# Embedding bags and MLP on one core: gathered rows added side by side, table pieces loaded in two paced halves

**Profiler page.** The page is one execution under the profiler, slowest core; times in us unless marked ns, Lnnn a source line. Parts: engine busy times, 40 slices in busy tenths (PEclk is TensorE's granted clock), DMA queues, the critical chain, the costliest instruction groups (busy, mean ns, idle before and its releaser), DMA issues.

```text
span 1349.6 us, 80068 instructions
## 1 busy us (share of the span) xinstructions
PE 1239.1 (92%) x37304; PEld 1068.9 (79%) x37304; DVE 1239.8 (92%) x1716; ACT 1066.3 (79%) x1177; POOL 918.0 (68%) x807
## 2 busy tenths in 40 slices
PE   6899898999999999899898998999989999898998
PEld 2788787888888789788787888888878888787943
DVE  6999998999999999999999999999999999999500
ACT  3789787888888879798897888988879888887801
POOL 4873778777777777777777777777777877730000
PEclk9899999999999999899999999999999999999999
DMA  6232424324243232433324243232432424325020
GB/s 198 64 85 56 107 66 108 89 75 99 53 133 80 72 85 75 105 76 106 85 67 111 69 107 85 75 99 66 120 85 68 93 69 123 86 62 159 6 77 1
DMA packets 60104, 116.11 MB, mean 86 GB/s; under 512 B 19073, under 2 KB 21889, under 8 KB 59776
## 3 DMA queue, kind: packets, MB, share of 16 engines
q1 hardware_dynamic: 34176, 84.73, 21.6%
q0 software_dynamic: 25600, 26.27, 10.6%
HBM read 108.30 MB, written 2.62 MB: 82 GB/s over the span
## 4 chain that ended last, share of the span: by engine, by line
DVE 46%; PE 43%; issue 9%; ACT 1%; DMA 1%; SPq 0%; DVEq 0%
DVE onehots L294 29%; PE ps_pooled L451 27%; PE ps_counts L432 11%; DVE table_rest L309 7%; DVE gathered_sum L317 5%; PE ps_counts L469 4%; DVE table_last_part L311 2%; PE ps_pooled L469 2%; ACT counts L379 1%; DVE lo_twice L279 1%; DVE pooled_stage L329 1%; DMA counts<-d_w1T 1%; DVE gathered_pooled L321 0%; DVE hi_twice L276 0%; DVE quotient L273 0%
## 5 line engine op out<-in xcount | busy, mean ns | idle before, releaser
L379 ACT ACTIVATE counts<-ps_counts 128x980 bf16<-128x980 f32 (+1 forms) x1144 | 1045.5, 984 | 196.1 <-PE ps_counts L432 178.3
L263 POOL DMA_INDIRECT gathered_rows<-tables,gather_row x800 | 917.1, 1146 | 276.1 <-issue 242.9
L451 PE MATMUL ps_pooled<-counts,table_rest 128*64 128x128 bf16 x8624 | 854.2, 223 | 12.6 <-issue 12.4
L451 PE MATMUL ps_pooled<-counts,table_raw 128*64 128x128 bf16 x8624 | 833.3, 223 | 18.7 <-issue 16.1
L451 PE MATMUL ps_pooled<-counts,table_last_part 128*64 128x128 bf16 x8624 | 818.3, 221 | 8.1 <-issue 7.8
L451 PEld LDWEIGHTS ps_pooled<-counts,table_raw 128*64 128x64 bf16 x8624 | 724.0, 111 | 70.1 <-issue 16.9
L451 PEld LDWEIGHTS ps_pooled<-counts,table_rest 128*64 128x64 bf16 x8624 | 744.9, 111 | 14.8 <-issue 14.6
L451 PEld LDWEIGHTS ps_pooled<-counts,table_last_part 128*64 128x64 bf16 x8624 | 740.7, 112 | 13.1 <-issue 12.8
L294 DVE TENSOR_TENSOR onehots<-hi_twice,ramp 128x1280 bf16<-128x1280 bf16 (+1 forms) x616 | 468.7, 761 | 22.7 <-PE ps_counts L432 22.4
L432 PE MATMUL ps_counts<-onehots 50*128 50x98 bf16 x11264 | 374.4, 206 | 55.8 <-DVE onehots L294 27.1
L294 DVE TENSOR_TENSOR onehots<-lo_twice,ramp 128x980 bf16<-128x980 bf16 (+1 forms) x616 | 380.5, 618 | 0.0
(11 more groups left out here) (31 smaller groups left out, 111.9 us busy)
## 6 DMA issues: line engine op xcount, KB each, us to landing
table_raw<-tables SPq DMA_DIRECT2D x88, 448.0 KB
table_raw<-tables SPq DMA_DIRECT2D x44, 416.0 KB
gathered_rows<-tables,gather_row POOLq DMA_INDIRECT x800
table_raw<-tables SPq DMA_DIRECT2D x22, 336.0 KB
index<-bag_index SPq DMA_DIRECT2D x22, 128.0 KB
table_raw<-tables SPq DMA_DIRECT2D x44, 60.0 KB
pooled_spill<-pooled_stage SPq DMA_DIRECT2D x10, 256.0 KB
counts<-pooled_spill SPq DMA_DIRECT2D x1, 2560.0 KB, 10.6
```

What stands on the lines that cost most here:

```text
L263: nc.gpsimd.indirect_dma_start(g_buf[n % NGB][:, s, j, :], None, tables.rearrange("t v e -> (t v) e"), bass.IndirectOffsetOnAxis(g_row[:, ...
L379: nc.scalar.activation(out, src, ACT.Copy).then_inc(counts_ready, 1)
L451: last = nc.tensor.matmul(ps_acc[t % 2][h:h + HALF, k * SLOT:(k + 1) * SLOT], part[x][:, w:w + E], cnt[:, l, :], start=(n < 2), stop=(n >= ...
```

**Old kernel.**

| what | value |
|---|---|
| time, median of three runs | 1349.33 us |
| the profiled execution: its own time, its span | 1351.51 us, 1349.6 us |
| PE busy, DVE busy | 1239.1 us, 1239.8 us (92% each) |
| ACT busy, POOL busy | 1066.3 us, 918.0 us |
| chain that ended last | DVE 46%, PE 43%, issue 9% |
| PE idle before L451 and L432 on issue | 36.4 us, 23.7 us |
| granted clock, 500 to 800 us; 800 to 1100 us | 0.98; 0.99 |
| in the same two stretches of 300 us: DVE busy | 296.28 us; 297.72 us |
| in the same two stretches: PE busy | 280.53 us; 278.05 us |
| output products with weights from table_raw and gathered_rows begin | 1291.11 us |
| DMA of the pooled sums back, 2560 KB | 10.6 us from issue to landing |

**Computes.**

```python
dense_x = mlp(dense_features, d_w1, d_b1, d_w2, d_b2)      # 512 -> 512 -> 64, relu both times
pooled = vmap(lambda tbl, idx: take(tbl, idx, axis=0).sum(axis=1))(emb_tables, sparse_features)
# emb_tables (26, 12500, 64) fp32, sparse_features (26, 512, 50): 50 rows summed per sample and table
features = concatenate([dense_x, pooled as (512, 26*64)], axis=1)
logits = mlp(features, o_w1, o_b1, o_w2, o_b2)             # 1728 -> 512 -> 1
```

**Change tried.** The gathered sets are taken table after table. A set is added to the one before it element by element in g_acc, and only the tenth set of a table is reduced over the five rows. The adds come at slots 2, 4, 6, 8, 10, 13, ... 87. The zeroing of the raw buffers moves to GpSimd, in ten parts. Each piece is loaded in two halves, each after its own count of groups of the table before. The index list of the gather is loaded ahead of the dense inputs, and the first counts stand ahead of and between the products of the first dense layer.

```diff
-    PACE = [NG + NG // 2, 2 * NG, 2 * NG + NG // 2]
+    TAIL = PIECE.index(LAST)
+    PACE = [[16, 22], [28, 34], [40, 46], [54, 56], [58, 60], [61, 63], [64, 66]]
...
-    SUM_AT = ((1, 3), (2, 3))
+    SUM_AT = 3
...
+    SUM_SLOT = [n * 11 // 5 + 2 for n in range(NSUM)]
...
         def loads_until(n):
-            return sum(16 * len(PARTS[x % NC]) for x in range(n % RAW, n + 1, RAW))
+            return sum(2 * 16 * len(PARTS[x % NC]) for x in range(n % RAW, n + 1, RAW))
+
+        def adds_until(n):
+            g, step = divmod(n, NSTEP)
+            return g * (NSTEP - 1) + max(step, 1)
...
-                w = slice(PIECE[c] * E, PIECE[c + 1] * E)
-                if n >= RAW:
-                    wait_used(sp, n - RAW)
-                for p0, p1 in PARTS[c]:
-                    sp.dma_start(raw[n % RAW][p0:p1, 0:w.stop - w.start], rows[p0:p1, w]).then_inc(table_loaded[n % RAW], 16)
+                at, middle, end = PIECE[c] * E, (PIECE[c] + PIECE[c + 1]) // 2 * E, PIECE[c + 1] * E
+                for half, (a, b) in enumerate(((at, middle), (middle, end))):
+                    if t >= 1:
+                        sp.wait_ge(group_ready, (t - 1) * GT + PACE[c][half])
+                    if n >= RAW and half == 0:
+                        wait_used(sp, n - RAW)
+                    for p0, p1 in PARTS[c]:
+                        sp.dma_start(raw[n % RAW][p0:p1, a - at:b - at], rows[p0:p1, a:b]).then_inc(table_loaded[n % RAW], 16)
...
-            sp.wait_ge(tails_zero, 1)
             for c in range(NC):
+                if c == TAIL:
+                    sp.wait_ge(tails_zero, RAW)
                 load_piece(c)
...
-                    if c < RAW - NC:
-                        sp.wait_ge(group_ready, t * GT + PACE[c])
                     load_piece((t + 1) * NC + c)
...
-            sp.wait_ge(g_summed, NSUM)
+            sp.wait_ge(g_added, adds_until(NSUM - 1))
             sp.dma_start(w_b, o_w1T[E + KA * P:, :].rearrange("(k p) n -> p k n", p=P)).then_inc(weights_loaded, 16)
...
+            pool.wait_ge(constants, 3)
+            for n in range(RAW):
+                c = n % NC
+                w = 0 if c >= TAIL else (PIECE[c + 1] - PIECE[c]) * E
+                nc.gpsimd.memset(raw[n][P - 32:P, w:], 0.0).then_inc(tails_zero, 1)
+                pool.wait_ge(tails_zero, n + 1)
...
-            def sum_gathered(n):
-                m, i = divmod(n, 2)
+            def add_gathered(n):
+                g, step = divmod(n, NSTEP)
+                if step == 0:
+                    return
                 dve.wait_ge(gathered[n % NGB], (n // NGB + 1) * (16 * GN))
-                dve.wait_ge(g_added, n + 1)
-                nc.vector.tensor_reduce(g_sum[:, :, :], g_buf[n % NGB][:, :, :, :].rearrange("p s j e -> p s e j"),
-                                        AX.X, ALU.add).then_inc(g_summed, 1)
-                dve.wait_ge(g_summed, n + 1)
-                pooled = g_pool[:, m % (G // 2), :].rearrange("p (s i e) -> p s i e", s=NSLOT, i=2)[:, :, i, :]
-                nc.vector.tensor_tensor(pooled, pooled, g_sum[:, :, :], ALU.add).then_inc(g_added, 1)
+                if step == 1:
+                    dve.wait_ge(gathered[(n - 1) % NGB], ((n - 1) // NGB + 1) * (16 * GN))
+                    if g >= 1:
+                        dve.wait_ge(g_summed, g)
+                    before = g_buf[(n - 1) % NGB]
+                else:
+                    dve.wait_ge(g_added, adds_until(n) - 1)
+                    before = g_acc
+                nc.vector.tensor_tensor(g_acc[:, :, :, :], before[:, :, :, :], g_buf[n % NGB][:, :, :, :], ALU.add
+                                        ).then_inc(g_added, 1)
+                if step == NSTEP - 1:
+                    dve.wait_ge(g_added, adds_until(n))
+                    pooled = g_pool[:, g // 2, :].rearrange("p (s i e) -> p s i e", s=NSLOT, i=2)[:, :, g % 2, :]
+                    nc.vector.tensor_reduce(pooled, g_acc[:, :, :, :].rearrange("p s j e -> p s e j"), AX.X, ALU.add
+                                            ).then_inc(g_summed, 1)
...
-                        if (k, p) in SUM_AT and 1 <= t <= NSUM // 2:
-                            sum_gathered(2 * (t - 1) + SUM_AT.index((k, p)))
+                        if p == SUM_AT and t * NSLOT + k in SUM_SLOT:
+                            add_gathered(SUM_SLOT.index(t * NSLOT + k))
...
-            nc.vector.memset(raw_all[P - 32:P, :], 0.0).then_inc(tails_zero, 1)
-            nc.vector.memset(g_pool[:, :, :], 0.0).then_inc(g_added, 1)
...
             for t in range(T):
                 table(t)
+            for n in range(NSUM):
+                if SUM_SLOT[n] >= T * NSLOT - 1:
+                    add_gathered(n)
...
+            for n in range(4):
+                count_group(0, n)
             pe.wait_ge(layer1_loaded, 2 * 16)
             for m in range(KH):
-                if m == KH - 1:
-                    for n in range(2):
-                        count_group(0, n)
                 if m >= 2:
                     pe.wait_ge(mlp_used, m - 1)
                 product(ps_acc[m % 2][:, :], [(w_d1[:, k, m * P:(m + 1) * P], xT[:, k, :]) for k in range(KD)])
-            for n in range(2, 4):
-                count_group(0, n)
+                for n in range(4 + 2 * m, 6 + 2 * m):
+                    count_group(0, n)
```

More of the change, by code:

```diff
@@ L62, in embedding_bag_mlp_program @@
     GN = NSLOT * GJ
-    NSUM = G * BAG // GJ
+    NSTEP = BAG // GJ
+    NSUM = G * NSTEP
     NGB = 3
+    SUM_SLOT = [n * 11 // 5 + 2 for n in range(NSUM)]
     MAGIC = 1.5 * 2.0 ** 23
     assert BAG % GJ == 0 and BAG <= HALF and ROWS % 2 == 0 and len(PIECE) == NC + 1
-    assert NSLOT * NC % NBUF == 0 and G % 2 == 0 and T % 2 == 0 and NSUM // 2 <= T - 2
+    assert NSLOT * NC % NBUF == 0 and G % 2 == 0 and T % 2 == 0
     ctx = ExitStack()
@@ L109, in embedding_bag_mlp_program @@
         g_buf = [g_rows[:, i * GN * E:(i + 1) * GN * E].rearrange("p (s j e) -> p s j e", s=NSLOT, j=GJ) for i in range(NGB)]
-        g_sum = sb("gathered_sum", [P, NSLOT, E], fp32)
+        g_acc = sb("gathered_added", [P, NSLOT, GJ, E], fp32)
         g_pool = sb("gathered_pooled", [P, G // 2, NSLOT * 2 * E], fp32)
@@ L163, in embedding_bag_mlp_program @@
         gathered = [sem(f"gathered{i}") for i in range(NGB)]
-        g_summed = sem("gathered_rows_summed")
-        g_added = sem("gather_added")
+        g_added = sem("gathered_rows_added")
+        g_summed = sem("gathered_table_summed")
         spilled = sem("spilled")
@@ L208, in _ @@
             load_index(0)
+            sp.dma_start(g_row[:, :], gather_index[:, :]).then_inc(g_idx_loaded, 16)
             with nc.allow_non_contiguous_dma(reason="bias columns, once"):
@@ L211, in _ @@
                     sp.dma_start(dst, src.rearrange("(k p) n -> p k n", p=P)).then_inc(layer1_loaded, 16)
-                sp.dma_start(g_row[:, :], gather_index[:, :]).then_inc(g_idx_loaded, 16)
                 for dst, src in ((w_d2, d_w2T.rearrange("(k p) n -> p k n", p=P)),
@@ L254, in _ @@
                                     base=0, pattern=[[-1, P]], channel_multiplier=1).then_inc(constants, 1)
+            pool.wait_ge(constants, 3)
[4 more added lines that the diff above has]
+                pool.wait_ge(tails_zero, n + 1)
             pool.wait_ge(rows_ready, G)
             for n in range(NSUM):
-                step, g = divmod(n, G)
+                g, step = divmod(n, NSTEP)
                 if n >= NGB:
-                    pool.wait_ge(g_summed, n - NGB + 1)
+                    pool.wait_ge(g_added, adds_until(n - NGB))
                 for x in range(GN):
@@ L391, in half_out @@
                                      ACT.Copy).then_inc(half_ready, 1)
+            for n in range(4):
+                copy_counts(0, n)
             act.wait_ge(dense_loaded, 6 * 16)
             for m in range(KH):
-                if m == KH - 1:
-                    for n in range(2):
-                        copy_counts(0, n)
                 relu(h_d[:, m, :], ps_acc[m % 2][:, :], b_d1[:, m:m + 1], m + 1)
-            for n in range(2, 3 + KH):
+                for n in range(4 + 2 * m, 6 + 2 * m):
+                    copy_counts(0, n)
+            for n in range(4 + 2 * KH, NG):
                 copy_counts(0, n)
             relu(dense_x[:, :], ps_acc[KH % 2][0:E, :], b_d2[:, :], KH + 1)
-            for n in range(3 + KH, NG):
-                copy_counts(0, n)
             for t in range(T):
@@ L461, in transpose_gathered @@
                     pe.wait_ge(constants, 3)
-                    pe.wait_ge(g_added, NSUM + 1)
+                    pe.wait_ge(g_summed, G)
                 for s in range(NSLOT):
@@ L480, in _ @@
                 product(ps_acc[m % 2][:, :], [(w_d1[:, k, m * P:(m + 1) * P], xT[:, k, :]) for k in range(KD)])
-            for n in range(2, 4):
-                count_group(0, n)
+                for n in range(4 + 2 * m, 6 + 2 * m):
+                    count_group(0, n)
```

(2 more changed lines are left out.)

**Forecast.** The prediction took VectorE to set the pace over most of the span, with TensorE about equal after the change: 1349 - 40 (twenty tables) - 4 (start) + 4 (end) = 1309 us, 8 times in 10 between 1293 and 1327 us.

**Effect.** The edit saved 3.7% of the run time.

The changed kernel takes 1300.47 us (median of four runs, 1299.22 to 1302.02) against 1349.05 us (median of four runs) for the kernel before on the same chip. The ratio is 0.9631, 95% interval 0.9599 to 0.9664. The profiled execution has a span of 1299.9 us.

What follows compares the result with a forecast made beforehand.

Steps and rivals of the forecast that it cites:

- the main term: Twenty middle tables: less summing on VectorE shortens each table by 2.0 us, 40 us in all.
- TensorE's own need with the new loads: Middle tables: TensorE needs about 54.5 us a table, with 2.7 us of idle time on issue in it.
- VectorE's cost: Gathered sums: 1.5 us an add, 64 us in all for 114 us removed; VectorE's table falls from 57.3 to 54.5 us.
- The spread loads may shorten the issue waits a little: Middle tables: spreading the piece loads might slightly cut TensorE's issue waits of about 60 us; no gain was counted.
- The forecast of 55.3 us a table: Middle tables: both engines at about 54.5 us, not without waits, take 55.3 us a table, against 57.3 before.
- the 0.8 us allowed for the two engines' waits on each other: Middle tables: engines at equal pace, joined by four one-hot buffers, wait on each other, so 54.5 becomes 55.3 us.
- Start: Kernel start: VectorE's memset goes, but TensorE's first layer still delays the last counts; some 4 us gained.
- End: Kernel end: 3.3 MB of weights load after the last add, beside 2.6 MB of sums, until near 1295 us; 4 us lost.
- The way to the other side: Late pieces: halves land 2.5 us late in every table, VectorE stalls, all gain is lost; about 1357 us; slower 0.03.

**Why the prediction was right, and which step of it was off.**

The prediction was 1309 us with a range of 1293 to 1327 us, and the kernel takes 1300.5 us. The direction and the main term were right. One step was mis-sized, TensorE's own need with the new loads, and part of the closeness is luck.

**The main cause is VectorE's smaller work.** VectorE set the pace of the kernel before: in the twenty tables between the first and the last join it was busy for 98.6% of the time. Summing the gathered sets side by side took its busy time in the whole kernel from 1239.8 to 1184.8 us. With the old form of the sums put back into the changed kernel, at the same places and with the new loads, VectorE had 47.1 us more and the kernel took 1346.4 us, 0.9970 of the time before: nearly the whole gain of 0.0369 is gone. The halved loads are the second cause. They are worth 18 us of the 49, but only once VectorE's work is smaller.

**VectorE's cost was sized well.** The prediction took 1.5 us for an add of 1280 fp32 elements and 64 us for all sums; the trace shows 1.485 us and 63.1 us. The Trainium skill, "VectorE: DVE Perf Modes", section "The perf-mode tier table", puts an fp32 tensor_tensor in the 1x tier, with 2293 ns for 2048 elements. By that rule 1280 elements are an estimated 1.43 us, and the trace agrees within 4% with its 1.485 us. It puts tensor_reduce in the 1x tier too; here a reduction reading 1280 elements took 2.42 us, and the measurement decides: the reduction is the dearer form.

**The step that failed: "The spread loads may shorten the issue waits a little".** The prediction kept 2.7 us a table of issue waits in TensorE's own need, which made it 54.5 us, the same as VectorE's. The issue waits fell from 60.1 to 18.9 us, by two thirds, to 0.9 us a table. Between the joins TensorE's own table is 52.1 us busy and 0.7 us of issue waits, 52.8 us and not 54.5. With whole pieces put back in the changed kernel the issue waits were 63.7 us and the kernel took 1321.6 us, 0.9767 instead of 0.9631: the loads are worth about 18 us once VectorE's work is smaller. By themselves, in the kernel before, they are worth 3 us (0.9976), although they take 45 us of issue waits away there too. It was also not the spreading: with halves but the old times the kernel took 1299.1 us.

**Where luck helped.** The forecast of 55.3 us a table came near the measured 54.78 us because two errors offset each other. Its premise, both engines at 54.5 us with the issue waits in place, is the changed kernel with whole pieces. There a table took 56.06 us in the profiled run, the slowest of four, so the 0.8 us allowed for the two engines' waits on each other were too few, by about half. The shorter issue waits, which the prediction left out of its sum, then took more than that back. The twenty tables gave 45.2 us where 40 us were forecast; the pace before was 57.04 us over all of them, where the prediction had read 57.3 us from twelve.

**The two parts are worth more together.** The changes to sums and start alone gave 0.0233 (with the old loads), the loads alone 0.0024, together they would be 0.0257 if they simply added; the whole change gave 0.0369. The 0.011 between them, 15 us, belongs to neither alone. In the kernel before, 45 us less of TensorE's waits gave 3 us, since VectorE was late anyway; with the smaller sums, 45 us less gave 18 us, less than half of them.

**What stays open: the clock.** The median granted clock was 0.986 in thirteen runs of the kernel before and 0.9955 in the four runs of the changed one. Ten runs of one and the same kernel, the one with the old sums put back, went from 1341.0 us at 0.987 to 1349.45 us at 0.977. From that and from the runs of the kernel before I estimate that 3 to 5 us of the gain go with the clock. No run separates whether the clock rose because TensorE waited less or for another reason.

**Start.** Forecast 4 us, from VectorE's memset that goes while the first layer still delays the last counts; measured 5.2 us: the first join starts at 100.79 us instead of 106.02 us. Its place scatters: with the new start it stood at 100.1 to 103.2 us in all runs, with the old one at 105.9 and 108.9 us. The reason given held, since VectorE still waits four times (1.87 to 3.49 us) for the counts between the first layer's products.

**End.** Forecast 4 us of loss, because the output weights load late and TensorE would wait for them. The loss after the last join is 0.7 us, and it is not that. The weights are indeed issued at 1220 us, and the pooled sums at 1226.80 us, landing after 13.4 us, at 1240.2 us. But TensorE is still pooling until 1241.43 us. Two terms were mis-sized. The DMA engines reached mostly 380 to 390 GB/s, where 330 had been taken. And TensorE's products begin 23.1 us after the last one-hots (1218.34 us), where it had been 18.8 us before, so the loads had more time. At 330 GB/s too, I estimate from the 5.9 MB and the start near 1222 us, they would have been through at about 1240 us. The 0.7 us are in TensorE's issue waits, 4.5 us after the last join instead of 2.3 us. This is the end of the one-hots, the schedule of SyncE's queue and the state of the DMA engines in the changed kernel; columns of the last fence are the 40 equal slices of the 50 us from 1195 us:

```profile
1218.34 0.36 DVE L310 TENSOR_TENSOR onehots<-lo_twice,ramp 128x392 bf16<-128x392 bf16 x1
```

```profile
1220.12 0.40 SPq L247 DMA_DIRECT2D gathered_rows<-o_w1T  x1
1220.57 1.41 SPq L249 DMA_DIRECT2D table_raw<-o_w1T  x1
1226.80 0.37 SPq L252 DMA_DIRECT2D counts<-pooled_spill  x1
```

```profile
GB/s 33 26 26 13 26 26 26 38 28 26 36 3 26 38 23 5 13 0 0 0 26 75 310 390 383 419 382 393 387 387 390 378 387 388 151 29 0 13 0 0
```

**The way to the other side.** The prediction feared halves that land 2.5 us late in every table. VectorE has 0.0 us of idle time before the 154 instructions that are the first on a loaded piece: it never happened.

**What to carry to other kernels.**

When two engines run within a few per cent of each other, price a change by pairs of runs: 45 us of TensorE's waits were worth 3 us while VectorE was late, and about 18 us after VectorE had been relieved. Where sets of rows are to be summed, add the sets to each other element by element and reduce once at the end, instead of reducing each; 1280 elements cost 1.49 us to add and 2.42 us to reduce. And look at waits that the profile calls issue on the engine with the most instructions: here the shape of the table loads set them, though TensorE's instructions show no wait for these loads.

**What the runs showed of the hardware.**

How the table loads are cut sets how long TensorE stands still on issue. With the smaller sums, its issue waits were 63.7 us with whole pieces (rows of up to 4096 bytes on 128 partitions), 48.6 us with such rows in transfers of half the partitions, and 27.5 us with rows half as long. The bytes, the conditions for issuing and the work of TensorE were the same. The long waits of the kernel before fall into bursts of the table loads. Its chain, and its windows around one of them (us, busy us of PE, PEld, DVE, ACT and POOL, granted clock, DMA share, GB/s):

```profile
724.83 2.24 issue
```

```profile
718.00:722.00 4.00, 4.00 (x141) 3.66 (x138) 3.40 (x7) 4.00 (x5) 3.09 (x4) 1.00 0.91 227
722.00:726.00 4.00, 2.83 (x98) 2.49 (x92) 3.97 (x5) 2.92 (x4) 3.39 (x3) 1.00 0.93 218
726.00:730.00 4.00, 2.93 (x98) 2.67 (x100) 4.00 (x6) 1.87 (x3) 3.09 (x4) 1.00 0.15 29
```

The DMA engines are over 90% busy when TensorE stops for 2.24 us. In the queues' table of both kernels the instructions are a queue of their own on these engines, 296 packets and 4.85 MB, 16.4 KB each; the table loads went from 34176 packets to 57276 for the same 84.7 MB when they were halved (rows of the changed kernel):

```profile
q1 hardware_dynamic: 57276, 84.74, 21.9%
...
q8 instruction: 296, 4.85, 1.6%
```

What TensorE waits for are its own instructions, and the packets of the traces show it. In the kernel before, 47 issue waits of TensorE are longer than 0.4 us, 56.6 us in all, and 45 of them end 1.2 to 1.7 us after a packet of the instruction queue has ended; of moments taken evenly over the span, 12% lie so. In the changed kernel it is 17 of 18; with whole pieces put back 44 of 44, with halves cut across the partitions 43 of 43, with halves cut along the row at the old times 23 of 23. From one of these waits to the next lie multiples of 256 recorded matmuls and weight loads, within two, in all cases but one, which is in the kernel before. Of TensorE's waits on VectorE over 0.4 us, only 2 of 21 end so.

The packets that TensorE waits for come behind table loads. In the kernel before, in the 3 us before such a packet began, the table loads' queue kept the 16 DMA engines 67% busy on average; before the other instruction packets, 13%. Of the instruction packets that began with that queue over 70% busy, TensorE waited for 22 of 26 with whole pieces, for 28 of 43 with the cut across the partitions and for 10 of 18 with the cut along the row. That it is the length of the rows which decides, and not how many partitions or bytes a transfer has, is argued from one pair of runs and not shown.

The Trainium skill, "Runtime: NRT & Kernel Launch", section "Instruction fetch mechanics", says that the stream is refilled in blocks of 16 KiB, 256 instructions, through a DMA queue of the sequencer's own; the queue's 16.4 KB a packet and the distances of 256 agree. It calls the cost mostly hidden: of the 296 packets of the kernel before TensorE waited long for only 45, but these cost 4% of the time. The Trainium skill, "DMA: Bandwidth & Descriptors", section "Queues, rings and completion order", says that a DMA engine takes turns between queues packet by packet. By that rule an instruction block would wait longer behind longer packets. The packets of the table loads' queue average 2.5, 2.3 and 1.5 KB for the issue waits of 63.7, 48.6 and 27.5 us, and this order agrees.
